# Expert tiles of a mixture-of-experts layer in two sets of images instead of one

## What was changed

The images are taken in two sets, 0 to 9 and 10 to 15, each with its own counts and table: 27 tiles for the first, 19 for the second. The first set's tiles are issued at the steps that `BESIDE` lists, inside iterations 16 to 21; the filler products there are gone. In those steps the tile's products use pOA, pSA, pM and pG, one bank each, and stay so for the second set (before, three of the products had two banks in turn). In iterations 16 and 17 Bm uses pSB alone. The first set's five groups are joined on VectorE after the tiles 36 to 40, the second set's three after the last tile. The expert weights are loaded in iteration 15, to which end w0 and wv lie between the two images' k0, q0 and v0.

```diff
-NT = (TOPK * NTOK - E) // TS + E
+SPLIT = 10
+
+
+def most_tiles(images):
+
+    return (TOPK * TOK * images - E) // TS + E
+
+
+SET_TILES = (most_tiles(SPLIT), most_tiles(B - SPLIT))
+SET_FIRST = (0, SET_TILES[0])
+NT = sum(SET_TILES)
...
-GATHER_AWAKE = 32
+GATHER_AWAKE = 16
+JOIN_FIRST = 33
+JOIN_LAG = 3
+BESIDE = {16: (6,), 17: (1, 2, 4, 5, 7), 18: (0, 1, 2, 3, 5, 6, 7), 19: (0, 1, 3, 4, 5, 7), 20: (0, 1, 3, 4, 6), 21: (0, 2, 4)}
...
+def beside(i, n):
+
+
+    if n not in BESIDE.get(i, ()):
+        return []
+    return [sum(len(BESIDE[j]) for j in BESIDE if j < i) + BESIDE[i].index(n)]
...
+            def gather(t):
+
+                if t >= XB:
+                    sp.wait_ge(y_w, t - XB + 1)
+                row = sp.value_load(t_row[0:1, t:t + 1], min_val=0, max_val=NULL_ROW)
+                sp.dma_start(xt2[:, t % XB, :, :], slots[bass.ds(row, TS), :].rearrange("(s p) c -> p s c", p=128))\
+                  .then_inc(x_dma[t % XB], 16)
...
+                if A is not None and A.j == B - 1:
+                    sp.wait_ge(g_ev, B * GU)
+                    sp.wait_ge(sa_mm, (B - 1) * AU)
+                    sp.wait_ge(oa_mm, (B - 1) * AU)
                     sp.dma_start(fw[:, :, 0:4 * 128], f1.rearrange("p (e k) -> p e k", e=E)).then_inc(d_fw, 16)
...
+                if A is None and R is not None and R.j == B - 4:
+                    sp.wait_ge(t_drow, 1)
+                    lists_landed(sp, 0)
+                    for t in range(XB):
+                        gather(t)
+                for n in range(8):
...
+                    for t in beside(i, n):
+                        if XB <= t + XB - 2 < SET_TILES[0]:
+                            gather(t + XB - 2)
...
+            sp.wait_ge(t_drow, 2)
+            lists_landed(sp, 1)
+            for t in range(SET_FIRST[1], NT):
+                gather(t)
+                if t == JOIN_FIRST + XB - 2:
+                    first_choices(0)
+            results(0)
+            first_choices(1)
+            results(1)
             sp.wait_ge(o_dma, 16 * NGRP)
...
+            def rows_depart(t):
+
+                pool.wait_ge(e_dst, 2 * t + 2)
+                pool.wait_ge(y_w, t + 1)
+                for n in range(NS):
+                    pool.indirect_dma_start(ysl, bass.IndirectOffsetOnAxis(ap=dst[:, t % YB, n:n + 1], axis=0),
+                                            yo[:, t % YB, n, :], None).then_inc(y_dma[t % YB], 16)
+
...
+                    for t in beside(i, n):
+                        if t >= 3:
+                            rows_depart(t - 3)
...
+            for t in range(SET_TILES[0] - 3, NT):
+                rows_depart(t)
...
+            def evict(t):
+
+                a.wait_ge(e_y, t + 1)
+                wait(a, y_T, t - 1)
+                a.activation(yt[:, t % 2, :], pM[:, 0:TS], ACT.Identity,
+                             bias=ws[:, t % STG, WT - 1:WT]).then_inc(y_ev, 1)
+
+            def tile(t):
+
+                if t < NT:
+                    gate(t)
+                if t > 0:
+                    evict(t - 1)
+                if t + 2 < NT and not t < SET_FIRST[1] <= t + 2:
+                    weights(t + 2)
...
+                    if A is None and M is not None and M.j == B - 1 and n == 1:
+                        a.wait_ge(oa_mm, B * AU)
+                        a.wait_ge(d_fw, 64)
+                        a.wait_ge(t_dexp, 1)
+                        weights(0)
+                        weights(1)
+                    for t in beside(i, n):
+                        tile(t)
...
+            def second_choices(s):
+
+                rows_landed(a, s)
+                for g in SET_GROUPS[s]:
+                    a.dma_start(yc[:, 1, g, :].rearrange("p (s c) -> p s c", c=C), ysl_v[1, g]).then_inc(y_in[loaded(g)[0]], 16)
+
+            a.wait_ge(t_dexp, 2)
+            weights(SET_FIRST[1])
+            weights(SET_FIRST[1] + 1)
+            for t in range(SET_FIRST[1], NT + 1):
+                tile(t)
+                if t == JOIN_FIRST:
+                    second_choices(0)
+            second_choices(1)
...
+            def table(s, part):
+
+                k, tiles = 17 * s, slice(SET_FIRST[s], SET_FIRST[s] + SET_TILES[s])
+                some = slice(0, SET_TILES[s])
+                wide = [128, SET_TILES[s], E]
+                if part == 0:
+                    last = (SPLIT, B)[s] - 1
+                    v.wait_ge(q_a1, last + 1)
+                    v.tensor_tensor(total[:, :], ahead[:, 1, :], both[:, last % 2, 1, :], ALU.add).then_inc(t_tot, 1)
+                    if s == 0:
+                        v.wait_ge(z_pool, 6)
+                        v.tensor_scalar(upto[:, :, :], upto[:, :, :], 0.0, None, ALU.is_ge).then_inc(z_order, 1)
+                if part == 1:
+                    v.wait_ge(t_mm, s + 1)
+                    v.tensor_copy(cnt[:, :], (pG, pOB)[s][:, 0:E]).then_inc(t_cnt, 1)
...
+            def tokens(t):
+
+                v.wait_ge(e_xT, t + 1)
+                wait(v, e_h2, t - 1)
+                v.tensor_copy(xs[:, t % 2, :], pG[:, 0:TS]).then_inc(e_x, 1)
+
+            def gated(t):
+
+                v.wait_ge(e_h2, t + 1)
+                v.wait_ge(e_sil, t + 1)
+                wait(v, e_y, t - 1)
+                for c in range(2):
+                    last = v.scalar_tensor_tensor(act[:, t % 2, c, :], pSA[:, c * TS:(c + 1) * TS],
+                                                  ws[:, t % STG, WT - 3 + c:WT - 2 + c], sil[:, t % 2, c, :],
+                                                  ALU.add, ALU.mult)
+                last.then_inc(e_gat, 1)
...
+            def weighted(t):
+
+                v.wait_ge(y_T, t + 1)
+                v.tensor_tensor(yo[:, t % YB, :, :], pG[:, TS:2 * TS].rearrange("p (s c) -> p s c", s=NS),
+                                xt2[:, t % XB, :, C:C + 1].to_broadcast([128, NS, C]), ALU.mult).then_inc(y_w, 1)
+
+            def tile(t):
+
+                if t + 1 < NT and t + 1 != SET_FIRST[1]:
+                    tokens(t + 1)
+                if 0 <= t - 2:
+                    rows_out(t - 2)
+                if t < NT:
+                    gated(t)
+                if 0 <= t - 2:
+                    weighted(t - 2)
+
+            def join(g):
+
+                if g == 0:
+                    v.wait_ge(res_dma, 16 * B)
+                v.wait_ge(y_in[loaded(g)[0]], loaded(g)[1])
+                v.tensor_tensor(yc[:, 0, g, :], yc[:, 0, g, :], res2[:, g * GRP:(g + 1) * GRP], ALU.add).then_inc(o_one, 1)
+                if g in SET_GROUPS[0] or g % 2 == 1:
+                    v.wait_ge(o_one, g + 1)
+                    v.tensor_tensor(yc[:, 0, g, :], yc[:, 0, g, :], yc[:, 1, g, :], ALU.add).then_inc(o_odd, 1)
...
+                    if K is not None and K.j == SPLIT - 1 and n < 7:
+                        table(0, n)
+                    if K is not None and K.j == SPLIT and n == 1:
+                        use_of_tiles(0)
+                    if M is not None and M.j == B - 1 and n == 2:
+                        tokens(0)
+                    if K is not None and K.j == B - 1 and n == 0:
+                        table(1, 0)
+                    for t in beside(i, n):
+                        tile(t)
+                    if K is not None and K.j == B - 1 and n == 1:
+                        for part in range(1, 7):
+                            table(1, part)
...
+            use_of_tiles(1)
+            tokens(SET_FIRST[1])
+            for t in range(SET_FIRST[1], NT + 2):
+                tile(t)
+                if JOIN_FIRST + JOIN_LAG <= t < JOIN_FIRST + JOIN_LAG + len(SET_GROUPS[0]):
+                    join(t - JOIN_FIRST - JOIN_LAG)
+            for g in SET_GROUPS[1]:
+                join(g)
...
+            def count(s):
+
+                pe.wait_ge(t_tot, s + 1)
+                if s == 0:
+                    pe.wait_ge(g_ev, B * GU)
+                pe.matmul((pG, pOB)[s][:, 0:E], ones[:, :], total[:, :], start=True, stop=True).then_inc(t_mm, 1)
+
+            def turn_tokens(t):
+
+                if t == 0:
+                    pe.wait_ge(t_cnt, 1)
+                pe.wait_ge(x_dma[t % XB], 16 * (t // XB + 1))
+                wait(pe, e_x, t)
+                wait(pe, y_w, t - 3 + (t == SET_FIRST[1]))
+                for n in range(NS):
+                    mm = pe.transpose(pG[:, n * 128:(n + 1) * 128], xt2[:, t % XB, n, 0:C], ident[:, :])
+                mm.then_inc(e_xT, 1)
+
+            def hidden(t, first_piece, bank, done):
+
+                for c in range(2):
+                    w = slice((first_piece + c) * 128, (first_piece + c + 1) * 128)
+                    mm = pe.matmul(bank[:, c * TS:(c + 1) * TS], ws[:, t % STG, w], xs[:, t % 2, :],
+                                   start=True, stop=True)
+                mm.then_inc(done, 1)
+
+            def projected(t):
+
+                if t == 0:
+                    pe.wait_ge(m_vev, B)
+                pe.wait_ge(e_gat, t + 1)
```

(184 more changed lines are left out.)

367 lines of the change are left out of this document (131 added, 236 removed).

## The computation

```python
logits = (jnp.einsum('btd,ed->bte', x, router_w) + router_b) / temp
topk_val, topk_idx = jax.lax.top_k(logits, TOP_K)
weights = jax.nn.softmax(topk_val, axis=-1)
onehot = jax.nn.one_hot(topk_idx, n_experts, dtype=x.dtype)
cw = jnp.einsum('btk,btke->bte', weights, onehot)
h = jnp.einsum('btd,efd->btef', x, fc1_w) + fc1_b
h1, h2 = jnp.split(h, 2, axis=-1)
a = jax.nn.silu(h1) * h2
y = jnp.einsum('bteh,edh->bted', a, fc2_w) + fc2_b
out = jnp.einsum('bted,bte->btd', y, cw)
...
t = t + _L1_ffn_ref(_ln_t(t), ...)
```

## Where the time went without the edit

| what | us |
|---|---|
| time, median of 3 runs (lowest to highest) | 679.51 (678.94 to 682.58) |
| profiled execution, span | 677.4 |
| busy in the span: TensorE / VectorE / ScalarE / GpSimd | 575.4 / 442.8 / 409.8 / 397.2 |
| last product of the windowed attention's scores starts | 426.8 |
| last scatter of the rows of a tile lands, first load of the join | about 653 |

### One profiled run, no edit

The page is one execution under the profiler, slowest core; times in us unless marked ns, Lnnn a source line. Parts: engine busy times, 40 slices in busy tenths (PEclk is TensorE's granted clock), DMA queues, the critical chain, the costliest instruction groups (busy, mean ns, idle before and its releaser), DMA issues.

```text
span 677.4 us, 18134 instructions
## 1 busy us (share of the span) xinstructions
PE 575.4 (85%) x6364; PEld 472.0 (70%) x6364; DVE 442.8 (65%) x1325; ACT 409.8 (60%) x915; POOL 397.2 (59%) x506
## 2 busy tenths in 40 slices
PE   3888889999889999999898899898937999999900
PEld 2766668777777777777777787676726788888800
DVE  4535677868778788788687787864333565656615
ACT  2455687787677787787776766553300666666600
POOL 5657754555547677677676665652464266666643
PEclk9579999999999999999999999999977999999965
DMA  7400422321412423323224233217211232323247
GB/s 206 150 20 2 118 52 75 123 56 73 126 39 102 111 64 112 96 69 122 77 77 127 53 100 111 63 50 219 64 43 57 55 91 84 91 85 91 68 157 243
DMA packets 54510, 63.07 MB, mean 93 GB/s; under 512 B 12978, under 2 KB 47794, under 8 KB 53906
## 3 DMA queue, kind: packets, MB, share of 16 engines
q1 hardware_dynamic: 48294, 49.59, 25.3%
q0 software_dynamic: 4544, 9.38, 4.1%
q10 hardware_dynamic: 1584, 2.95, 1.2%
HBM read 35.74 MB, written 28.64 MB: 95 GB/s over the span
## 4 chain that ended last, share of the span: by engine, by line
PE 39%; DVE 17%; issue 16%; POOL 14%; ACT 7%; DMA 5%; SPq 1%; ACTq 0%; DVEq 0%; POOLq 0%
POOL slots L552 4%; PE pOA L1330 3%; PE pTA L1452 3%; PE pSA L1452 3%; POOL pa L622 2%; PE pSB L1452 2%; PE pSA L1278 2%; PE pTB L1452 2%; DVE mxb L985 2%; PE pOA L1463 2%; PE pOB L1463 2%; DMA q<-qst 2%; DVE mxa L1024 2%; ACT ptb L753 2%; PE pTB L1289 2%
## 5 line engine op out<-in xcount | busy, mean ns | idle before, releaser
L622 POOL TENSOR_TENSOR pa<-pa,mxa 128x512 f32<-128x512 f32 x64 | 66.8, 1044 | 81.7 <-DVE mxa L1024 81.5
L666 POOL DMA_INDIRECT ysl<-yo,dst x78 | 75.7, 970 | 58.1 <-DVE yo L1168 41.5
L753 ACT ACTIVATE ptb<-pTB 128x512 f32<-128x512 f32 x128 | 76.7, 599 | 46.6 <-PE pTB L1289 46.4
L630 POOL TENSOR_TENSOR pa<-pa,rca 128x512 f32<-128x512 f32 x64 | 66.9, 1046 | 58.9 <-DVE rca L1044 57.3
L1034 DVE TENSOR_REDUCE sma<-pa 128x8 f32<-128x512 f32 x64 | 43.8, 684 | 54.2 <-ACT pa L749 54.2
L552 POOL DMA_INDIRECT slots<-rec,slot x64 | 64.9, 1014 | 15.8 <-issue 13.9
L781 ACT ACTIVATE pta<-pTA 128x512 f32<-128x512 f32 x64 | 39.0, 609 | 36.0 <-PE pTA L1371 35.0
L985 DVE TENSOR_REDUCE mxb<-pSB 128x2 fp32r<-128x512 f32 x64 | 43.7, 683 | 20.6 <-PE pSB L1254 20.5
L749 ACT ACTIVATE pa<-pa 128x512 f32<-128x512 f32 x64 | 40.5, 632 | 26.2 <-POOL pa L622 26.2
L1289 PE MATMUL pTB<-q,kbd 100*128 100x256 f32 x256 | 54.6, 295 | 0.8 <-ACT ptb L753 0.8
L1142 DVE COPY xs<-pG 128x256 f32<-128x256 f32 x39 | 16.6, 425 | 53.5 <-PE pG L1445 53.5
(11 more groups left out here) (231 smaller groups left out, 1717.6 us busy)
## 6 DMA issues: line engine op xcount, KB each, us to landing
slots<-sel_dram SPq DMA_DIRECT2D x16, 1040.0 KB
kbd<-kst SPq DMA_DIRECT2D x128, 48.0 KB, 2.1
q<-qst SPq DMA_DIRECT2D x64, 96.0 KB, 2.2
xt<-slots SPq DMA_DIRECT2D x39, 130.0 KB, 2.2
xch<-x_ch_dram SPq DMA_DIRECT2D x4, 512.0 KB, 6.9
xt<-x_tok_dram SPq DMA_DIRECT2D x16, 128.0 KB, 2.3
xch<-t SPq DMA_DIRECT2D x16, 128.0 KB, 5.6
fw<-f_dram SPq DMA_DIRECT2D x1, 2048.0 KB, 9.1
```

The costliest lines, as they stand in the source:

```text
L622: pool.tensor_tensor(pa[:, u, :, :], pa[:, u, :, :], mxa[:, u % 2, :].unsqueeze(2).to_broadcast([128, 8, WIN]), ALU.subtract).then_inc(sa_ ...
L630: pool.tensor_tensor(pa[:, u, :, :], pa[:, u, :, :], rca[:, b, :].unsqueeze(2).to_broadcast([128, 8, WIN]), ALU.mult).then_inc(sa_nrm, 1)
L666: pool.indirect_dma_start(ysl, bass.IndirectOffsetOnAxis(ap=dst[:, t % YB, n:n + 1], axis=0), yo[:, t % YB, n, :], None).then_inc(y_dma[t ...
L753: a.activation(ptb[:, h % PTBUFS, :, :], pTB[:, :].rearrange("p (a b) -> p a b", a=2), ACT.Exp).then_inc(st_exp, 1)
```

## Measured

Change in run time: +4.0%.

The changed kernel takes 707.94 us, median of 4 runs (703.97 to 713.87), beside 679.23 us (678.63 to 682.58) before: ratio 1.0398, 95% interval 1.0328 to 1.0469. It is slower by some 29 us. Times are medians of all runs of a kernel; ratios leave out a run that is over 1.5% slower than the fastest of the same kernel. The profiled execution took 713.87 us and has a span of 712.1 us.

The account below looks back on a forecast made before the run. Chains of small steps were taken to bound the drain (427 to 523 us), TensorE the tiles after it. 560 + 59 + 6 + 25 = 650, plus 2 for measured time: 652 us, range 632 to 678.

Parts of the forecast that it names:

- The sizes behind the drain: After the drain: 18 steps of 3.3 us, 59 us; five first-set joins, 6 us; about 25 us after last token copy.
- Two engines near 120 us: In the drain, TensorE and GpSimd interleave imperfectly: 130 us, so the second set's first tile starts near 560 us.
- The sum of TensorE's work, 118 us, and of GpSimd's, 122 us: Drain: TensorE's own 36 us plus 27 tiles of 3.06 us; GpSimd's 48 + 9 + 54 x 1.2 us.
- TensorE's term: In the drain, 36 us of TensorE's own work plus 27 x 3.06 us of tiles, 118 us.
- the forecast's own prices: In the drain, GpSimd's scatters cost 1.0 us each and about 0.3 us of issue; 54 row scatters join 31 of records.
- Taking the filler away: In the drain, filler products of 28.2 and 10.2 us are dropped, leaving TensorE 36 us of its own work.
- The window: The drain, 427 to 523 us before the change, where chains of small steps set the pace, takes 27 tiles.
- The strongest way against the forecast: Drain: in-order queues add attention and tile steps, 96 + 27 x 3.06 = 179 us; end near 700 us; slower 0.15.

## Afterwards

### Why the prediction was wrong

The change puts 27 of the expert tiles into the attentions' drain. Forecast were 652 us instead of 679; measured were 708 (ratio 1.0398, interval 1.0328 to 1.0469). The main cause: a tile beside the attentions is hidden only in small part. Alone it costs 3.06 us. In the drain's tail, behind image 13's routing, it costs 2.3 to 2.4 us. Beside the last attention heads, between the routing of image 11 and of image 13, it costs 3.6 us as a mean of ten, of which 1.3 us are loads of ScalarE's function tables. And the two sets need 46 tiles instead of 39. So 27 tiles at 2.35 us, 63 us, eat up nearly all that 20 fewer steps and a shorter end save, 58 and 10 us. Nothing is left to pay for the loads, 13 us, and for what the drain grew by apart from tiles and loads, 16 us. With 18 of the 27 tiles left out, and all else of the change kept, the kernel took 0.9734 of the time before instead of 1.0398: 45 us for 18 tiles, 12 fewer table loads among them.

**The sizes behind the drain were about right, as errors cancelled.** Forecast were 59 us for 18 steps of 3.3 us, 6 us for the first set's joins and 25 us after the last token copy. Measured were 58.4 us, joins included, and 28.2 us. One bank for each product did not lengthen the steps: all but two stay at 3.0 to 3.1 us, the first takes 4.4, and a join of the first set shows in one step of 5.4 us only.

**The step that failed: "Two engines near 120 us ... I take 130 us, so the second set's first tile starts near 560".** It started at 625.5 us; the stretch that had been 96 us became 184, and the windowed attention's last scores ahead of it came 12 us later than before. The sum of TensorE's work, 118 us, and of GpSimd's, 122 us, is a bound from below, and nothing in the profile said that the drain would come near it. TensorE's term was also too small: it was busy for 145 us, at a mean clock of 0.88, which is more than the 130 us taken for the whole. GpSimd was busy for 95 us and idle for 21 us more at the issue of its scatters; the forecast's own prices, 1.0 and 0.3 us a scatter, give 127 and not 122 us. ScalarE, which the sum left out, was busy for 118 us. None of them filled the 184 us. The idle time stood inside a chain of waits that goes round the engines, and the tile's chain was put beside it step by step, in a fixed order. Beside the last heads VectorE waited 13.9 us for the tiles' Silu, ScalarE 13.3 us for the heads' scores, and TensorE 8.4 us until the Silu had read the one bank of a tile's first product. How much two banks would give back was not tested. The tail shows the price best: 35.6 us with no tile, 47.3 with 5, 76.0 with 17, 99.4 with 27.

**Taking the filler away was no gain.** Its 38 us were counted as TensorE time set free. They had stood in waits, so that no stretch became shorter without them, and it costs: from image 9's to image 11's routing the mean granted clock fell from 1.00 to 0.77 (a mixture of 2.4 and 1.2 GHz) and the stretch grew from 48.3 to 58.3 us. With filler put back there the clock is 1.00 and the stretch 53.5 us; the time, 703.7 us, fell by less than the runs can separate from the changed kernel's. Beside the last heads, with neither filler nor tile, the stretch took 41.9 us at a mean clock of 0.62, against 35.4 us at 1.00 before.

**The window is shorter than the drain.** The prediction counted from 427 us. The first tile's tokens are copied at 466.2 us and the third's at 494.0. Image 9's records must be scattered, counted and gathered first, and the first gathers start at 459.8 us.

**What was not seen: the function tables.** Tiles need Silu, heads and router Exp; side by side they make ScalarE load a table 25 times in the drain, 1.283 us each, where the kernel before loads one from its first tile on. The Trainium skill, ScalarE: Activation LUTs, section "What ACT_TABLE_LOAD costs", gives about 1283 ns for the load; by that the trace agrees. The same section of the Trainium skill adds a drain of about 1380 ns to each switch; here a load starts 0.01 to 0.02 us after the exponential before it ends and the Silu 0.01 to 0.02 us after the load, so this trace shows 1.3 us a switch and the measurement decides. These 32 us are not the main cause either: with Exp in place of Silu, and so one table, the heads stretch shrank from 78.2 to 65.4 us, the tail stayed, and the kernel took 698.7 us (ratio 1.0280). One table and the filler together gave 691.2 us, still 1.0188 of the time before. The rule of the Trainium skill, on the same page in the section "Table sets: the hidden batching unit", to batch activations by set, fits one run: with all 27 tiles behind the last head, and only five loads left from the first tile on, the kernel took 694.2 us (ratio 1.0207 against 1.0398). Its heads stretch and tail together took 141.3 us, about the 140.1 us of the kernel with one table and the tiles beside the heads, so the place itself gave nothing that these runs show beyond the loads.

**The strongest way against the forecast came close, in part by luck.** It said that the queues would add attention step and tile step, 96 + 27 x 3.06 = 179 us of drain and an end near 700 us. Measured: 184 us and 708 us. The kind was right, but a tile added 2.35 us without its loads and not 3.06, and loads and the lost filler made up the difference. It was given no more than 0.15.

The balance of the two traces: +10.0 us from iterations 14 to 16, +42.8 beside the heads, +40.4 in the tail, -57.8 from 20 tile steps less at the end, -9.9 from the shorter join and last rows, and 9.1 us before image 9, of which the other six kernels, with the same work up to there, lose between 0.6 and 8.1. The 93 us of the first three can be split by the runs into 10.0 + 6.5 (heads without a tile) + 27 x 2.35 (tiles) + 12.8 (loads); each figure rests on one profiled execution. Why half of the 10 us in iterations 14 to 16 remains with the clock restored stays open. So does why a tile in the tail costs 2.4 and not less: TensorE's and GpSimd's busy time there (62.6 and 54.2 of 76.0 us) leave some room, and moving a tile's first products to the end of the step, the one other order that was tried, made it 726.6 us. With four tiles instead of ten beside the heads that stretch took 62.9 us, 6.5 more than a line from 41.9 to 78.2 us gives, and that is open too.

### What to carry to other kernels

In this kernel idle time inside a chain of dependent steps was not room. Before work is moved beside such a chain, on engines that take their steps in a fixed order, price it near its full step and see whether the move still pays. Here a moved tile saved 3.06 us at the end and cost 2.4 to 3.6 us in the drain, so there was little to gain even before the extra tiles. Splitting work that is rounded up to tiles costs the extra tiles at that price (seven here), and mixing stages mixes their ScalarE tables.

### What the runs showed of the hardware

A table load of ScalarE took 1.283 us each time and stood between an activation's neighbours with 0.01 to 0.02 us of gap, so that alternating two functions costs 2.6 us a round. The granted clock of TensorE was at its lower level, 1.2 of 2.4 GHz, for parts of the drain. From image 9's to image 11's routing its mean was 1.00 with filler before the change, 0.77 without it, and 1.00 and 0.94 in two kernels with filler put back. Beside the last heads it was 0.62 without tiles, 0.70 with four, 0.89 with ten, and 1.00 with filler and no tile before the change.
